# A two-layer graph kernel: in the circular-correlation stage, transposed edges from the host, a plain fp32 message, one wide addition on VectorE, the edge half's fold on GpSimd

## The diff under test

The host hands the edge attributes in a second time, transposed (`edge_t`), and the stage loads them with features on partitions; TensorE's transposes of the edges and ScalarE's copy of their upper half are gone. Where targets are not sorted, a new block gathers and transposes the edges on the chip into `sorted_t`; with this input its body is skipped. The fold of the edges moves from VectorE to GpSimd, at lag 2. The pairwise addition of the products moves from GpSimd (lag 6, two instructions of 128 x 512) to VectorE (lag 2, one of 128 x 1024), and two of the four products become one instruction of 128 x 1024; for this, the sign in `sigma` is turned round. The message is made of plain fp32 products, 8 matmuls a tile in place of 24 of fp32r, and the high and low parts of the sums are gone. The two transforms have separate PSUM tiles, and the lags of scan, message and store are shorter.

```diff
+    sorted_t = nc.dram_tensor("sorted_t", (D, EP), F32, kind="Internal").ap()
...
-        w_msg = [sb(f"w_msg{k}", [P, C, D], F32R, at=early) for k in range(2)]
+        w_msg = sb("w_msg", [P, C, D], at=early)
...
+        mem = ExitStack()
+        with mem, nc.Block() as block:
+            order_now = sb("order_now", [P, J], I32, at=mem)
+            edge_now = sb("edge_now", [P, J, D], at=mem)
+            edge_cols_t = sb("edge_cols_t", [P, C, TILE], at=mem)
+            ps_u = ps("ps_u", [P, C, TILE], mem)
+
+            @block.gpsimd
+            def _(pool):
+                with pool.If(pool.value_load(unsorted[0:1, 0:1]) > 0):
+                    b_edge = nc.gpsimd.to_reg(E - 1)
+                    with pool.Fori(0, ET) as t:
+                        nc.gpsimd.tensor_copy(out=order_now[:, :], in_=edge_cols[:, ds(t * J, J)]).then_inc(u_idx, 1)
+                        pool.wait_ge(u_idx, t + 1)
+                        pool.sem_inc(carrier, 1)
+                        for j in range(J):
+                            nc.gpsimd.indirect_dma_start(
+                                out=edge_now[:, j, :], out_offset=None, in_=edge_attr,
+                                in_offset=bass.IndirectOffsetOnAxis(ap=order_now[:, j:j + 1], axis=0),
+                                bounds_check=b_edge, oob_is_err=False).then_inc(u_rows, 16)
...
-            es = sb("b_es_sb", [P, 4, J, D], at=mem)
+            es = sb("b_es_sb", [P, 4, C, TILE], at=mem)
             upper_x = sb("upper_x", [P, TILE], at=mem)
-            upper_e = sb("upper_e", [P, TILE], at=mem)
             fold_x = sb("fold_x", [P, 2, 2, TILE], at=mem)
             fold_e = sb("fold_e", [P, 2, 2, TILE], at=mem)
             fx = sb("fx", [P, 2, 2, TILE], at=mem)
             fe = sb("fe", [P, 2, 2, TILE], at=mem)
-            prod = sb("prod", [P, 2, 4, TILE], at=mem)
-            z = sb("z", [P, 2, C, TILE], at=mem)
+            prod = sb("prod", [P, 2, C, TILE], at=mem)
+            z = sb("z", [P, C, TILE], at=mem)
             zs = sb("zs", [P, 2, C, TILE], at=mem)
-            zp = [sb(f"zs{k}", [P, 2, C, TILE], F32R, at=mem) for k in range(2)]
             keeps = sb("keeps", [P, 4, TILE], BF16, at=mem)
             rows = sb("b_rows_sb", [P, 4, J, D], at=mem)
             ps_x = ps("b_ps_x", [P, C, TILE], mem)
-            ps_e = ps("b_ps_e", [P, C, TILE], mem)
-            ps_f = ps("b_ps_f", [P, 2, TILE], mem)
+            ps_fx = ps("b_ps_fx", [P, 2, TILE], mem)
+            ps_fe = ps("b_ps_fe", [P, 2, TILE], mem)
             ps_m = ps("ps_m", [P, J, D], mem)
 
             @block.gpsimd
             def _(pool):
                 b_x1 = nc.gpsimd.to_reg(N - 1)
-                b_edge = nc.gpsimd.to_reg(E - 1)
-
-                def gather_nodes(w, rings):
+
+                def gather_nodes(w):
                     need(pool, b_xt, w.t - 3)
-                    stage_indices(pool, src_cols, w, ET, 0, b_xs, b_idx, rings)
+                    stage_indices(pool, src_cols, w, ET, 0, b_xs, b_idx)
                     gather(x1, b_x1, xs, w, 0, b_xs)
 
-                def gather_both(w):
-                    gather_nodes(w, 2)
-                    need(pool, b_et, w.t - 3)
-                    stage_indices(pool, edge_cols, w, ET, 1, b_es, b_idx, 2)
-                    gather(edge_attr, b_edge, es, w, 1, b_es)
-
-                def combine(w):
-                    s = w.slot(2)
-                    pool.wait_ge(b_prod, w.t + 1)
-                    need(pool, b_sc, (w.t - 1) * C)
+                def fold_edges(w):
+                    landed(pool, b_es, w)
+                    need(pool, b_fe, (w.t - 1) * 2)
                     for m, sign in ((0, ALU.add), (1, ALU.subtract)):
-                        nc.gpsimd.tensor_tensor(out=z[:, s, m, :], in0=prod[:, s, 2 * m, :],
-                                                in1=prod[:, s, 2 * m + 1, :], op=sign).then_inc(b_z, 1)
-
-
-                with pool.If(pool.value_load(unsorted[0:1, 0:1]) > 0):
-                    pipelined(pool, ET, [(6, combine), (0, gather_both)])
-                with pool.Else():
-                    pipelined(pool, ET, [(6, combine), (0, lambda w: gather_nodes(w, 1))])
+                        nc.gpsimd.tensor_tensor(out=fold_e[:, w.slot(2), m, :], in0=es[:, w.slot(4), 0, :],
+                                                in1=es[:, w.slot(4), 1, :], op=sign).then_inc(b_ef, 1)
...
+                pipelined(pool, ET, [(0, gather_nodes), (2, fold_edges)])
 
             @block.sync
             def _(sp):
-                def load_edges(w):
-
-                    need(sp, b_et, w.t - 3)
-                    for j in range(J):
-                        n = max(1, min(P, E - ((ET - 1) * TILE + j * P))) if w.last else P
-                        at = min(E - 1, w.t * TILE + j * P) if w.last else w.t * TILE + j * P
-                        sp.dma_start(es[0:n, w.slot(4), j, :], edge_attr[ds(at, n), :]).then_inc(b_es[w.slot(4)], 16)
-
-                with sp.If(sp.value_load(unsorted[0:1, 0:1]) < 1):
-                    pipelined(sp, ET, [(0, load_edges)])
+                def load_edges(table, width):
+                    view = table.rearrange("(c p) e -> p c e", p=P)
+
+                    def load(w):
+                        n = width - (ET - 1) * TILE if w.last else TILE
+                        need(sp, b_ef, (w.t - 3) * 2)
+                        sp.dma_start(es[:, w.slot(4), :, 0:n], view[:, :, ds(w.t * TILE, n)]
+                                     ).then_inc(b_es[w.slot(4)], 16)
+                    return load
+
+                with sp.If(sp.value_load(unsorted[0:1, 0:1]) > 0):
+                    pipelined(sp, ET, [(0, load_edges(sorted_t, EP))])
+                with sp.Else():
+                    pipelined(sp, ET, [(0, load_edges(edge_t, E))])
...
-                def turn_e(w):
-                    landed(pe, b_es, w, J)
-                    need(pe, b_ef, w.t)
-                    for c in range(C):
-                        mm = transpose_rows(es[:, w.slot(4), :, :], ps_e, 1 - c, P)
-                    mm.then_inc(b_et, 1)
-
+                def dft(w, folded, taken, source, dest, done, steps=1):
+                    for m in range(2):
+                        pe.wait_ge(folded, w.t * steps + (m + 1 if steps == 2 else 1))
+                        need(pe, taken, w.t * 2 + m - 1)
+                        nc.tensor.matmul(dest[:, m, :], dft_sb[:, m, :], source[:, w.slot(2), m, :],
+                                         start=True, stop=True).then_inc(done, 1)
 
                 def dft_x(w):
-                    pe.wait_ge(b_xf, w.t + 1)
-                    for m in range(2):
-                        need(pe, b_fec, w.t * 2 + m - 1)
-                        nc.tensor.matmul(ps_f[:, m, :], dft_sb[:, m, :], fold_x[:, w.slot(2), m, :],
-                                         start=True, stop=True).then_inc(b_fx, 1)
+                    dft(w, b_xf, b_fxc, fold_x, ps_fx, b_fx)
 
                 def dft_e(w):
-                    pe.wait_ge(b_ef, w.t + 1)
-                    for m in range(2):
-                        pe.wait_ge(b_fxc, w.t * 2 + m + 1)
-                        nc.tensor.matmul(ps_f[:, m, :], dft_sb[:, m, :], fold_e[:, w.slot(2), m, :],
-                                         start=True, stop=True).then_inc(b_fe, 1)
+                    dft(w, b_ef, b_fec, fold_e, ps_fe, b_fe, 2)
 
                 def message(w):
                     if w.base is None and w.k == 0:
-                        pe.wait_ge(b_ws, 4)
+                        pe.wait_ge(b_ws, 3)
                     need(pe, b_rows, w.t * 2)
-                    pe.wait_ge(b_zl, (w.t + 1) * C)
+                    pe.wait_ge(b_sc, (w.t + 1) * C)
                     for j in range(J):
-                        for k, (kw, kz) in enumerate(PRODUCTS):
-                            for c in range(C):
-                                mm = nc.tensor.matmul(ps_m[:, j, :], zp[kz][:, w.slot(2), c, j * P:(j + 1) * P],
-                                                      w_msg[kw][:, c, :], start=(k + c == 0),
-                                                      stop=(k == 2 and c == C - 1))
+                        for c in range(C):
+                            mm = nc.tensor.matmul(ps_m[:, j, :], zs[:, w.slot(2), c, j * P:(j + 1) * P],
+                                                  w_msg[:, c, :], start=(c == 0), stop=(c == C - 1))
                     mm.then_inc(b_msg, 1)
 
-                pipelined(pe, ET, [(0, turn_x), (1, dft_x), (0, turn_e), (5, message), (1, dft_e)])
+                pipelined(pe, ET, [(0, turn_x), (0, dft_e), (1, dft_x), (4, message)])
 
             @block.scalar
             def _(act):
-                def upper_half(w, source, turned, dest, folded, done):
-                    act.wait_ge(turned, w.t + 1)
-                    need(act, folded, w.t)
-                    nc.scalar.activation(dest[:, :], source[:, 1, :], ACT.Copy).then_inc(done, 1)
-
```

(129 more changed lines are left out.)

## The program it belongs to

```python
def ccorr(a, b):
    return jnp.fft.irfft(jnp.conj(jnp.fft.rfft(a, axis=-1)) * jnp.fft.rfft(b, axis=-1), n=a.shape[-1], axis=-1)

# layer 0: x = layernorm(x + segment_max(relu((x[dst] - x[src]) @ theta.T + x[src] @ phi.T + biases), dst))
# layer 1, node_ft = x after layer 0, edge_ft = edge_attr:
loop_msg = ccorr(node_ft, loop_rel) @ w_loop
msg = ccorr(node_ft[src], edge_ft) @ w_in
agg = jax.ops.segment_sum(msg, dst, num_segments=n_nodes) * norm
h = tanh(batchnorm(agg + w_bias + loop_msg))
# result: x = layernorm(x + h)
```

## Baseline

| | us |
|---|---|
| median of 3 executions | 2439.86 |
| lowest, highest | 2438.04, 2447.11 |
| span of the profiled execution | 2444.7 |

### One profiled run, no edit

The page is one execution under the profiler, slowest core; times in us unless marked ns, Lnnn a source line. Parts: engine busy times, 40 slices in busy tenths (PEclk is TensorE's granted clock), DMA queues, the critical chain, the costliest instruction groups (busy, mean ns, idle before and its releaser), DMA issues. The chain is left out here.

```text
span 2444.7 us, 40353 instructions
## 1 busy us (share of the span) xinstructions
PE 1862.8 (76%) x9826; PEld 1480.0 (61%) x9826; DVE 1892.2 (77%) x4283; ACT 1550.3 (63%) x2749; POOL 1615.1 (66%) x1625
## 2 busy tenths in 40 slices
PE   3888868788888886788888885888888886555553
PEld 2666757666767664466656655777767765444443
DVE  4999976666676766799999996666666656788887
ACT  2555546666676765687777773444444443899998
POOL 4777737777777775888888864777777775233333
PEclk9999989999988998899999997999999999555555
DMA  2555556766666665555555534666565554999998
GB/s 82 189 186 184 184 196 183 216 198 209 203 197 188 204 189 176 159 174 171 167 170 170 171 106 151 220 209 193 190 197 181 185 185 146 355 401 400 401 401 315
DMA packets 210840, 513.47 MB, mean 210 GB/s; under 512 B 44776, under 2 KB 94126, under 8 KB 210796
## 3 DMA queue, kind: packets, MB, share of 16 engines
q1 hardware_dynamic: 92072, 225.96, 29.3%
q10 hardware_dynamic: 62276, 199.50, 20.9%
q0 software_dynamic: 56448, 87.51, 12.6%
HBM read 387.04 MB, written 192.50 MB: 237 GB/s over the span
## 5 line engine op out<-in xcount | busy, mean ns | idle before, releaser
L462 POOL DMA_INDIRECT mg<-max_rows,idx x392 | 423.6, 1081 | 148.8 <-issue 103.8
L462 POOL DMA_INDIRECT ag<-agg_rows,idx x392 | 395.8, 1010 | 149.4 <-issue 104.9
L816 PE MATMUL p_ps_a<-w_dst,p_xt_sb 128*128 128x256 f32 x1568 | 402.1, 415 | 93.6 <-ACT p_xt_sb L835 93.6
L816 PEld LDWEIGHTS p_ps_a<-w_dst,p_xt_sb 128*128 128x128 f32 x1568 | 320.5, 210 | 151.9 <-ACT p_xt_sb L835 95.6
L1251 PE MATMUL q_ps_h<-q_xt,w_h 128*128 128x512 f32 x1176 | 330.4, 417 | 89.5 <-DVE an L1332 89.4
L462 POOL DMA_INDIRECT b_xs_sb<-x,idx x196 | 270.8, 1382 | 71.0 <-issue 50.3
L489 PE MATMUL ps_y<-ident,th 128*128 128x128 f32 (+1 forms) x784 | 189.5, 422 | 167.8 <-ACT th L1414 139.4
L1251 PEld LDWEIGHTS q_ps_h<-q_xt,w_h 128*128 128x128 f32 x1176 | 211.8, 194 | 141.5 <-issue 102.6
L489 PEld LDWEIGHTS ps_y<-ident,th 128*128 128x128 f32 (+1 forms) x784 | 151.5, 220 | 205.5 <-DVE r_res L1461 154.1
L462 POOL DMA_INDIRECT xs<-in_x,idx x196 | 223.2, 1139 | 74.0 <-issue 48.9
L1332 DVE TENSOR_SCALAR an<-ag,norm_node 128x256 f32<-128x256 f32 x392 | 122.7, 374 | 189.1 <-DMA ag<-agg_rows,idx 189.1
(11 more groups left out here) (151 smaller groups left out, 4271.6 us busy)
## 6 DMA issues: line engine op xcount, KB each, us to landing
x_ring<-x SPq DMA_DIRECT2D x194, 512.0 KB, 6.0
p_x<-in_x SPq DMA_DIRECT2D x97, 512.0 KB, 4.3
x<-yo ACTq DMA_DIRECT2D x97, 512.0 KB
out<-r_yo ACTq DMA_DIRECT2D x97, 512.0 KB, 6.5
h_t<-hs ACTq DMA_DIRECT2D x73, 512.0 KB, 2.9
ht<-h_t SPq DMA_DIRECT2D x73, 512.0 KB, 7.3
max_rows<-rows ACTq DMA_DIRECT2D x49, 512.0 KB, 4.0
agg_rows<-b_rows_sb ACTq DMA_DIRECT2D x49, 512.0 KB, 2.7
```

The source lines that it names most:

```text
L462: nc.gpsimd.indirect_dma_start(out=dest[:, w.slot(4), j, :], out_offset=None, in_=table, in_offset=bass.IndirectOffsetOnAxis(ap=idx[:, rin ...
L816: mm = nc.tensor.matmul(ps_a[0:n, w.slot(2), j, :], xt[:, w.slot(2), c, j * P:j * P + n], w_dst[:, c, :], start=(c == 0), stop=(c == C - 1))
```

## Expected

It took GpSimd and VectorE, both full and holding each other up, to bound the correlation stage. Terms -20 - 29 + 10 + 3 gave -36, tempered to about -30: 2410 us, between 2368 and 2446.

## Timing with the edit

Run time went up by 1.4%.

The changed kernel takes 2475.5 us (2475.3 to 2480.4, 4 runs) and the kernel before 2440.7 us (2438.0 to 2447.1, 4 runs): a ratio of 1.0142, 95% interval 1.0121 to 1.0162. It is 35 us slower. The profiled executions span 2473.7 and 2444.7 us.

The account below looks back on a forecast made before the run.

Parts of the forecast that it names:

- its surest term: End of the correlation stage: shorter lags of combine and scan cut the time after the last gather from 54 to 25 us.
- VectorE 1.4 us lighter: Correlation stage, per tile: VectorE loses low parts (1.3 us) and edge fold (1.35), gains one wide addition of about 1.2.
- for the cadence: Correlation stage: gathers less slowed by VectorE's SBUF traffic, 0.4 us a tile of at most 1.7, 20 us over 49 tiles.
- for folds ahead of the last gather: End of the correlation stage: about four more folds on GpSimd stand ahead of the last gather, costing 10 us.
- for the start: Start of the stage: the added block costs some 3 us.
- its fold replaces its addition pass for pass: GpSimd in the correlation stage: loses the combine, gains a fold of the same two shapes, 2.6 for 2.6 us a tile.
- The rival that hit the number: GpSimd's fold runs against VectorE's scans, 1 us more a tile: +49 - 19 + 3, about 2473 us; slower given 0.10.

## Review

### Why the prediction was wrong

**The main cause.** The change shortened VectorE's scan from lag 4 to lag 2, the lag at which ScalarE loads its mask and in whose iteration TensorE makes the message that frees the scan's buffer. With the scan moved back by one iteration and everything else of the change kept, the kernel took 2433.4 us in place of 2475.5: 42 us, more than the whole loss of 35. Beside the kernel before, measured again along with each, the ratio went from 1.0142 to 0.9982. The cadence, the time from one tile to the next, had gone from 9.76 to 10.57 us and came back to 9.91. The short lag was seen to cost in two places.

One is a loop: spectra, issue of the mask's load, landing, scan, multiplication. VectorE waits 3.0 us in each tile for the mask, where by its records it hardly idled before. With GpSimd's folds cut to one column this loop alone still took 10.2 us a tile (2458.4 us in all), more than the 9.76 of the kernel before.

The other is GpSimd, which set the cadence in both kernels. From its first gather of the stage to its last it waited for no other engine, and this stretch grew from 463.4 to 490.1 us: 11 us in the gathers, 10 in the index copies, 6 in six passes more ahead of the last gather. With the scan moved back it was 464.4 us. From 1200 to 1400 us every gather of the changed kernel that took longer than 1.00 us lay beside a VectorE pass over SBUF, so it is likely that the short lag put VectorE's passes where they hold GpSimd up more; this is read from the traces and not isolated by a run.

**The step that failed.** The prediction took the shorter lags only as a gain at the stage's end, 25 us in place of 54, and called this its surest term. It never asked what the longer lags bought while the pipeline was full: a mask loaded two iterations ahead, a message long finished, and VectorE's passes placed where they were. It counted engine time (VectorE 1.4 us lighter, TensorE and ScalarE lighter too) and not the loop that ties them. Its terms beside the profiled executions, counted as it did by the first and the last gather: for the cadence -20 us, measured +21 (gathers and index copies); for the end -29, measured 0; for folds ahead of the last gather +10, measured +6; for the start +3, measured +3. The first two are the ones that failed.

**The end.** From the last gather's start to the end of VectorE's last scan it was still 53.8 us (1467.1 to 1520.9), so the 29 us did not come: the tiles behind the last gather went at the loop's own 10.0 and 9.7 us. GpSimd now runs 2.5 tiles ahead of TensorE when it issues its last gather (the last transpose is at 1493.1), so the waiting tiles stand behind it. Counted from the last transpose to the issue of the last store, the end is 12 us shorter. The folds ahead of the last gather were those of three tiles and not of four: twelve additions of 128 x 512 stood behind it before, six folds after.

**The cadence.** The prediction said that GpSimd is full and that its fold replaces its addition pass for pass (2.6 for 2.6 us). This part was right: the folds took 1273 ns each where the additions took 1283, and with the scan moved back and the two folds cut to one column the kernel took 2341.8 us against 2433.4 with whole folds. The change gave GpSimd no less to do, and even with the scan moved back it gains only 0.2% on the kernel before. The prediction also said that lighter work on VectorE would let the gathers run faster, 0.4 us a tile. Their mean went from 1427 to 1522 ns instead. With the scan moved back it was 1317, which is the 0.4 us expected, but the folds then took 1429 ns each and gave 0.3 of it back.

**The rival that hit the number.** It said that the fold on GpSimd would run against VectorE's scans, 1 us more a tile, and gave about 2473 us. Its sum holds +49 for the cadence and -19 for the end; counted by TensorE's transposes, from 9.76 to 10.57 us a tile, the trace has +39 and -12. So the number is near, but by another way than the one named, and in that it was lucky. The two engines do hold each other up, yet the folds were not stalled (1273 ns against 1283 for the pass before) and the scans' mean is only 0.19 us longer; what grew on GpSimd were the gathers and the index copies. And with the same folds on GpSimd and the scan moved back, the folds were stalled (1429 ns) and the kernel was 42 us faster.

**Why the mask alone was not enough.** With only its load two iterations earlier the kernel took 2473.4 us. The scan then waited for the message of two tiles before, its records and the folds' grew, and GpSimd stayed full. With the folds nearly gone, where GpSimd leaves room, the loops can be read one by one: mask late 10.2 us a tile, mask early 9.2 (held by the message), scan one iteration later 7.9. How the 42 us divide between the loop and the placing of VectorE's passes against GpSimd's work, which moved with it, these runs don't separate.

### What to carry to other kernels

A lag in a software pipeline is slack for everything that the step consumes, so before one is shortened list each input and each buffer that the step waits for, and the iteration in which its maker produces it; what falls into the same iteration is on the loop with its full latency, 3.4 us from the issue of the small mask load to the scan here. Before a wait is called the cause, look at whether the engine that sets the cadence waits at all: here taking away a wait of 3.0 us a tile gained nothing while GpSimd was full, and 53 us once its folds were nearly gone. A step moved from the end of one iteration to the front of the next has not moved. When two engines are both full, work taken from the one need not show a gain until the other is relieved.

### What the runs showed of the hardware

Passes of VectorE that read two operands from SBUF did not advance beside GpSimd's passes. The changed kernel's timeline at the end of the stage:

```profile
1466.90 1.21 DVE L1160 TENSOR_TENSOR z<-prod 128x1024 f32<-128x1024 f32 x1
...
1469.00 7.37 POOL L1018 TENSOR_TENSOR fold_e<-b_es_sb 128x512 f32<-128x512 f32 x6
...
1471.04 7.59 DVE L1168 TENSOR_TENSOR_SCAN zs<-keeps,zs,z 128x512 f32<-128x512 bf16 x2 [2.93 <-DMA keeps<-keep_row]
...
1478.55 0.66 DVE L1152 TENSOR_TENSOR prod<-fx,fe 128x512 f32<-128x512 f32 x1
```

Two scans, 2.46 us elsewhere, took 7.59 and ended 2.3 us after the last of six folds of GpSimd, which lost nothing (1.23 us each). The Trainium skill, in "SBUF — State Buffer", section "SBUF: two separate sides", says that the port pair which the two engines share is an exclusive lock held for the whole instruction and that the other fully blocks; by that rule, the trace agrees. In the kernel before, VectorE's folds from PSUM at 1207.60 and 1208.20 us took 0.67 us each beside a GpSimd pass, and the product from SBUF at 1208.80 took 1.62 and ended 0.6 us after that pass.

Of the 75 gathers in the changed kernel from 1200 to 1400 us, the ten with no SBUF pass of VectorE beside them, or only a sliver of one, took 1.00 us each; of the 65 beside such a pass six took 1.00 and the others 1.23 to 2.10. The index copy took 0.19 us in the run with the folds cut to one column and the mask late, 0.67 in the kernel before and 1.14 after.

The mask's load, 128 partitions of 1 KB, took 3.2 us (median, 2.9 to 3.7) from issue to landing. The Trainium skill, in "DMA: Bandwidth & Descriptors", section "Anatomy of one DMA — SWDGE (gpsimd) path", gives about 2 us of fixed cost for a DMA on GpSimd's path; this one is issued by ScalarE and measured longer, and the measurement is what the loop is worked out from.

Where TensorE waited longer, less clock was granted: the mean from 1200 to 1400 us was 0.98 of the upper level (2.4 GHz) before, 0.91 after and 0.80 with the fold on VectorE, where TensorE stood idle for up to 6 us at a time. The 128 x 512 transform of the edges took 0.59 us on average in the first and 1.10 in the last. No run changes the clock alone, so its share in the times is not shown.
